# Wide attentions: inverse totals spread by DMA, maxima turned in fp32r, P V in one burst per head step

### What does this kernel compute?

```python
def _L3_attn_ref(x, Wq, Wk, Wv, Wo, bo):      # H, D = 16, 64; _L0 the same, without the mask
    ...
    scores = jnp.einsum('bhqd,bhkd->bhqk', q, k)
    causal = jnp.tril(jnp.ones((t, t), dtype=bool))
    scores = jnp.where(causal, scores, -jnp.inf)
    attn = jax.nn.softmax(scores / np.sqrt(D).astype(np.float32), axis=-1)
    ctx = jnp.einsum('bhqk,bhkd->bhqd', attn, v)
    ...
    return ctx @ Wo + bo
```

### Which lines change?

The inverse totals are no longer spread by TensorE and copied by ScalarE: the SP queue sends eight DMAs for each group, each of which copies one row of the inverse (128 floats) to 64 partitions. The maxima and the identity of the turn become fp32r tiles. Both key tiles of P V of a head step stand together, with `totals` ahead of them, and the reciprocal comes ahead of the first maxima of the step. The Q/K weights get three slots in place of two, and some scratch in the feature tile moves.

```diff
-    QR = 5
+    QR, WS = 5, 3
...
-        nm = tmp("neg_max", [P, 2, Q])
+        nm = tmp("neg_max", [P, 2, Q], F32R)
+        ident_r = tmp("ident_r", [P, P], F32R)
...
-        yg = core.h[:, 2 * S:3 * S].rearrange("p (q d) -> p q d", q=Q)
+        yg = core.h[:, 3 * S:4 * S].rearrange("p (q d) -> p q d", q=Q)
         rzb = core.h[:, 2 * S:3 * S]
-        more_sums = core.h[:, 0:S], core.h[:, 3 * S:4 * S]
+        more_sums = core.h[:, 0:S], core.h[:, S:2 * S]
         key_sums = lambda j: zs[:, j % 2, :] if j % 4 < 2 else more_sums[j % 2]
-        spread = core.h[:, S:2 * S].rearrange("p (q d) -> p q d", q=Q)
...
+                    sp.dma_start(wq_s[:, g % WS, :], wq[in_batch(g), :, :]).then_inc(wslot[g % WS].sem, 16)
+                    sp.dma_start(wk_s[:, g % WS, :], wk[in_batch(g), :, :]).then_inc(wslot[g % WS].sem, 16)
+
+                def spread_totals(g):
+                    sp.wait_ge(*z_inverse(g + 1))
+                    if g:
+                        sp.wait_ge(*ctx_made(g))
+                    for c in range(Q):
+                        for h in range(2):
+                            row = 32 * c + 16 * h
+                            sp.dma_start(rzb[half(h), c * P:(c + 1) * P], rz[row:row + 1, :].unsqueeze(1).broadcast_to([1, DV, P]))\
+                              .then_inc(z_spread.sem, 16)
+
+                for g in range(WS):
+                    load(g)
                 sp.dma_start(wo_sb[:], wo.rearrange("g f n -> f g n")).then_inc(loaded.sem, 16)
                 sp.dma_start(bo_sb[:], bo.broadcast_to([P, P])).then_inc(loaded.sem, 16)
-                for g in range(2, NG):
-                    sp.wait_ge(*w_split(g - 1))
-                    load(g)
+                sp.wait_ge(*w_split(1))
+                load(3)
+                for g in range(NG):
+                    if g + 4 < NG:
+                        sp.wait_ge(*w_split(g + 2))
+                        load(g + 4)
+                    spread_totals(g)
...
-                    pe.matmul(turned, nm[:, j % 2, :], core.ident[:], start=True, stop=True).then_inc(max_turned.sem, 1)
+                    pe.matmul(turned, nm[:, j % 2, :], ident_r[:], start=True, stop=True).then_inc(max_turned.sem, 1)
...
                     pe.wait_ge(*z_summed(2 * g + 2))
-                    pe.wait_ge(*ctx_made(g))
+                    pe.wait_ge(*z_inverse(g))
                     for h in range(2):
                         for c in range(Q):
                             mm = pe.matmul(z_ps[32 * c:32 * c + 32, 0:P], to_rows[:, h, :], key_sums(2 * g + h)[:, c * P:(c + 1) * P],
                                            start=h == 0, stop=h == 1, tile_position=(0, 32 * c), skip_group_check=True)
                     mm.then_inc(z_full.sem, 1)
-
-                def spread_totals(g):
-                    pe.wait_ge(*z_inverse(g + 1))
-                    for c in range(Q):
-                        mm = pe.matmul(z_ps[:, c * P:(c + 1) * P], spread[:, c, :], rz[:], start=True, stop=True)
-                    mm.then_inc(z_spread.sem, 1)
...
                         turn_max(j - 1)
+                    if has_v and chunk:
+                        totals(g)
                     if has_v:
                         times_v(g, chunk)
+                        times_v(g, chunk + 1)
                     if has_t:
                         scores_t(j - 1, 0)
                     if j < NJ:
                         scores(j, 1)
-                    if has_v and chunk:
-                        totals(g)
                     if has_t:
                         scores_t(j - 1, 1)
                     if j < NJ:
                         scores(j, 2)
-                    if has_v:
-                        times_v(g, chunk + 1)
                     if has_t:
                         scores_t(j - 1, 2)
-                    if has_v and chunk:
-                        spread_totals(g)
                     if j < NJ:
                         scores(j, 3)
...
-                def copy_totals(g):
-                    act.wait_ge(*z_spread(g + 1))
-                    if g:
-                        act.wait_ge(*ctx_made(g))
-                    if in_batch(g) == 1 and batch(g):
-                        act.wait_ge(*x_added(batch(g)))
-                    act.copy(rzb, z_ps[:]).then_inc(z_copied.sem, 1)
...
-                        for i in range(3):
+                        for i in range(Q):
                             exps(j - 1, i)
-                    if j % 2 == 0 and 4 <= j < 2 * NG + 4:
-                        copy_totals((j - 4) // 2)
-                    if 1 <= j <= NJ:
-                        exps(j - 1, 3)
...
                 def invert(g):
                     dve.wait_ge(*z_full(g + 1))
+                    if g:
+                        dve.wait_ge(*z_spread(128 * g))
                     dve.reciprocal(rz[:], z_ps[:, 0:P]).then_inc(z_inverse.sem, 1)
 
                 def normalise(g):
-                    dve.wait_ge(*z_copied(g + 1))
+                    dve.wait_ge(*z_spread(128 * (g + 1)))
                     dve.wait_ge(*o_full(g + 1))
...
+                    if ends:
+                        invert(g)
                     for i in range(Q):
                         if i == 3 and ends:
                             normalise(g)
...
                             maxima(j, i)
                         if j < NJ and t < NG and i in (1, 2):
                             (low_of_k if j % 2 else low_of_q)(2 * t + i - 1)
-                        if i == 0 and ends:
-                            invert(g)
```

More of the change, by code:

```diff
@@ L464, in wide_attention @@
     NG, NJ = B * G, B * HEADS
-    QR = 5
+    QR, WS = 5, 3
     (loaded, x_biased, bo_gated, q_full, k_full, q_high, k_high, q_made, k_made, s_full, neg_max, max_turned, max_placed,
-     probs_full, probs, masked, z_step, z_summed, z_full, z_inverse, z_spread, z_copied, o_full, ctx_made, y_full, y_gated, x_added,
+     probs_full, probs, masked, z_step, z_summed, z_full, z_inverse, z_spread, o_full, ctx_made, y_full, y_gated, x_added,
      w_high, w_split, cleared) = (signal(core, n) for n in (
          "loaded", "x_biased", "bo_gated", "q_full", "k_full", "q_high", "k_high", "q_made", "k_made", "s_full", "neg_max",
-         "max_turned", "max_placed", "probs_full", "probs", "masked", "z_step", "z_summed", "z_full", "z_inverse", "z_spread", "z_copied", "o_full",
+         "max_turned", "max_placed", "probs_full", "probs", "masked", "z_step", "z_summed", "z_full", "z_inverse", "z_spread", "o_full",
          "ctx_made", "y_full", "y_gated", "x_added", "w_high", "w_split", "b_cleared"))
-    wslot = [signal(core, "weights_slot0"), signal(core, "weights_slot1")]
-    CLEARS = 9
+    wslot = [signal(core, f"weights_slot{n}") for n in range(WS)]
+    CLEARS = 8
     Z_STEPS = Q if causal else Q - 1
@@ L478, in wide_attention @@
         psum = lambda name, shape: ctx.enter_context(nc.psum_tensor(f"{name}_{layer}", shape, F32))
-        wq_s, wk_s = tmp("wq_slot", [P, 2, P]), tmp("wk_slot", [P, 2, P])
+        wq_s, wk_s = tmp("wq_slot", [P, WS, P]), tmp("wk_slot", [P, WS, P])
         w_hi, w_lo = tmp("w_high", [P, 2, 2, P], F32R), tmp("w_low", [P, 2, 2, P], F32R)
@@ L526, in split @@
                 def split(g):
-                    s = g % 2
-                    pool.wait_ge(*wslot[s](32 * (g // 2) + 32))
+                    s, r = g % 2, g % WS
+                    pool.wait_ge(*wslot[r](32 * (g // WS) + 32))
                     if g >= 2:
@@ L531, in split @@
                     for m, w in enumerate((wq_s, wk_s)):
-                        last = pool.tensor_tensor(w_hi[:, s, m, :], w[:, s, :], core.zeros[:, 0:P], ALU.add)
+                        last = pool.tensor_tensor(w_hi[:, s, m, :], w[:, r, :], core.zeros[:, 0:P], ALU.add)
                     last.then_inc(w_high.sem, 1)
@@ L535, in split @@
                     for m, w in enumerate((wq_s, wk_s)):
-                        last = pool.tensor_tensor(w_lo[:, s, m, :], w[:, s, :], w_hi[:, s, m, :].bitcast(F32),
+                        last = pool.tensor_tensor(w_lo[:, s, m, :], w[:, r, :], w_hi[:, s, m, :].bitcast(F32),
                                                   ALU.subtract)
@@ L572, in _ @@
                 split(1)
-                pool.memset(spread, 0.0).then_inc(cleared.sem, 1)
+                pool.tensor_tensor(ident_r[:], core.ident[:], core.zeros[:, 0:P], ALU.add).then_inc(cleared.sem, 1)
                 pool.memset(to_rows[:], 0.0).then_inc(cleared.sem, 1)
                 pool.wait_ge(*cleared(2))
[L576 to L579, removed]
                 for h in range(2):
@@ L584, in _ @@
                 for h in range(2):
-                    pool.wait_ge(*cleared(7 + h))
+                    pool.wait_ge(*cleared(6 + h))
                     pool.memset(k_b[max_rows(h), h::2, :].bitcast(F32), 1.0).then_inc(cleared.sem, 1)
@@ L783, in _ @@
                     high_of_k(h, other).then_inc(k_high.sem, 1)
-                for j in range(NJ + 4):
```

(5 more changed lines are left out.)

### What does the profiler show before the change?

How to read it: one execution, slowest core, us unless ns; L and a number is a source line. 1 busy time by engine, 2 the same in 40 slices (tenths; PEclk the granted TensorE clock), 3 DMA queues, 4 the chain that set the end, 5 groups by cost and what they waited for, 6 DMA issues and landing times. The chain is left out here.

```text
span 2630.7 us, 38426 instructions
## 1 busy us (share of the span) xinstructions
PE 2164.1 (82%) x11900; PEld 1523.2 (58%) x11900; DVE 1781.1 (68%) x3566; ACT 1305.8 (50%) x2392; POOL 1035.3 (39%) x1853
## 2 busy tenths in 40 slices
PE   6699999995998799999599996489769999996052
PEld 5355555553776488888467774268546666665051
DVE  3476777665998477777499995569746766663333
ACT  3466666653787344444355554345546666653030
POOL 0566565652221433333122210034146666661415
PEclk8799999996999799999699997689879999996586
DMA  3000000001110000000121100034100000000072
GB/s 112 24 9 9 11 9 9 9 1 66 65 56 9 8 5 4 4 4 1 42 69 54 34 17 3 4 120 150 61 21 11 11 11 11 11 4 1 30 210 65
DMA packets 81289, 88.94 MB, mean 34 GB/s; under 512 B 16028, under 2 KB 64727, under 8 KB 80983
## 3 DMA queue, kind: packets, MB, share of 16 engines
q1 hardware_dynamic: 77816, 78.79, 9.6%
q0 software_dynamic: 3328, 8.33, 1.0%
HBM read 75.34 MB, written 11.80 MB: 33 GB/s over the span
## 5 line engine op out<-in xcount | busy, mean ns | idle before, releaser
L751 ACT ACTIVATE probs_t<-p_ps 128x512 f32<-128x512 f32 (+3 forms) x512 | 264.6, 518 | 215.2 <-PE p_ps L644 198.4
L802 DVE TENSOR_REDUCE neg_max<-s_ps 128x1 f32<-128x512 f32 (+3 forms) x512 | 295.7, 578 | 57.2 <-PE s_ps L627 32.1
L1872 DVE TENSOR_TENSOR a_low_e<-weighed_e,a_high_e 128x512 fp32r<-128x512 f32 (+1 forms) x324 | 269.5, 832 | 0.3
L655 PE MATMUL o_ps<-probs_t,v 128*64 128x512 f32 (+3 forms) x1024 | 234.8, 537 | 3.3 <-POOL probs_t L546 2.4
L79 PE MATMUL up_ps<-h_high_e,w_high_e 128*128 128x512 f32 (+1 forms) x520 | 209.6, 403 | 19.4 <-DVE h_low_e L1896 19.2
L1813 ACT CAST a_high_e<-weighed_e 128x512 fp32r<-128x512 f32 (+1 forms) x324 | 199.2, 615 | 51.6 <-DVE weighed_e L1867 50.1
L640 PE MATMUL p_ps<-q_parts,k_parts_a 128*128 128x512 f32 (+3 forms) x512 | 224.3, 438 | 0.5 <-ACT probs_t L751 0.4
L1245 ACT ACTIVATE probs_t<-p_ps 128x512 f32<-128x512 f32 (+3 forms) x256 | 111.3, 437 | 218.9 <-PE p_ps L1109 218.9
L1599 POOL TENSOR_TENSOR w_high_e<-w_slot_e,zeros 128x256 fp32r<-128x256 f32 (+3 forms) x49 | 74.6, 1523 | 365.3 <-PE up_ps L81 213.1
L81 PE MATMUL up_ps<-h_high_e,w_low_e 128*128 128x512 f32 (+1 forms) x520 | 206.8, 398 | 0.0
L80 PE MATMUL up_ps<-h_low_e,w_high_e 128*128 128x512 f32 (+1 forms) x520 | 206.6, 397 | 0.0
(11 more groups left out here) (317 smaller groups left out, 5407.4 us busy)
## 6 DMA issues: line engine op xcount, KB each, us to landing
g_slot_e<-g_rows SPq DMA_DIRECT2D x66, 512.0 KB, 3.8
wq_slot<-l_wq SPq DMA_DIRECT2D x80, 64.0 KB, 1.8
slots_in<-zeros SPq DMA_DIRECT2D x8, 512.0 KB, 7.4
wk_slot<-l_wk SPq DMA_DIRECT2D x64, 64.0 KB, 2.0
w_slot_e<-l_w SPq DMA_DIRECT2D x16, 256.0 KB, 2.9
se_xb<-slots_in SPq DMA_DIRECT2D x16, 256.0 KB, 3.1
se_w<-l_w SPq DMA_DIRECT2D x16, 256.0 KB, 3.5
slots_out<-se_y POOLq DMA_DIRECT2D x16, 256.0 KB, 3.2
```

Source lines behind the costliest of these rows:

```text
L655: mm = pe.matmul(o_ps[half(h), seen(c)], core.v[:, batch(g) * Q + c, f:f + DV], pt[:, j % 4, c, seen(c)], start=c == 0, stop=c == Q - 1, s ...
L751: act.activation(pt[:, j % 4, i, seen(i)], p_ps[:, i % 2, seen(i)], ACT.Exp).then_inc(probs.sem, 1)
L802: dve.tensor_reduce(nm[:, j % 2, i:i + 1], s_ps[:, i % 2, 0:keys(i)], AX_X, ALU.max, negate=True)\
L1872: dve.tensor_tensor(a_lo[:, u % 4, :], a_f[:, u % 4, :], a_hi[:, u % 4, :].bitcast(F32), ALU.subtract)\
```

### What were the times without the change?

| | |
|---|---|
| median of 3 runs | 2640.38 us (2634.82 to 2642.32) |
| the profiled execution | 2632.71 us, span 2630.7 us, granted clock 0.902 |
| whole span, busy | PE 2164.1, PEld 1523.2, VectorE 1781.1, ScalarE 1305.8, GpSimd 1035.3 us |
| layer 0 wide attention, 94 to 580 us (486) | PE 469.6, VectorE 340.6, ScalarE 305.7, GpSimd 287.8 us; PE clock 0.98 |
| layer 3 wide attention, 1944 to 2392 us (448) | PE 420.6, VectorE 297.0, ScalarE 268.7, GpSimd 281.1 us; PE clock 0.98 |
| one maxima over 128x512 | 0.69 us on VectorE |
| the reciprocal of 128x128 | 0.96 us on VectorE |

### What was expected?

TensorE was taken to set the pace, with even steps ending on VectorE. Gaining 24 us non-causal and losing 11 causal gave 13 us less, stretched to about 16 for burst and totals: 2624 us, range 2575 to 2675.

### Did it help?

Run time went up by 10.8%.

The changed kernel takes 2924.67 us (2921.85 to 2927.44) against 2639.93 us: a ratio of 1.108, 95% interval 1.106 to 1.110. It is 285 us slower; the forecast was 2624 us, with a range up to 2675.

A forecast was written before the change was run, and what follows sets the result against it.

The forecast's parts named there:

- the transfers, and not VectorE's own work, would end the wait of the even head step: Multiply in even steps: transfers land about 6.5 us from the turn, VectorE's own work arrives at 5.2 (non-causal) or 4.4 (causal).
- only 8.0 us in both layers: Even step: non-causal 8.31 to about 8.0 us, gain 0.3; causal 7.19 to about 8.0, loss 0.8.
- the term for the eight transfers: Even step, one queue: issue 0.33 us, about 0.37 to the next, landing 1.8; first issue at 2.0, landed about 6.5.
- The clock was put at nothing: TensorE in both wide attentions: the forecast's sum has no term for a lower clock behind a wait.
- The bad case that I named: Even step: eight transfers landing 1 us later cost 64 us in 64 pairs, about 2688 us; slower had chance 0.34.
- VectorE's own work would reach the multiply 5.2 us behind the turn in layer 0: Even step, non-causal layer: without the DMA wait, VectorE would reach the context multiply 5.2 us from the turn.
- The odd step's gain of 0.45 us from turn and burst: Odd step, TensorE alone the limit: fp32r turn 0.3 to 0.1 us, twice, and one P V burst saving about 0.25.
- taking four fp32 matmuls off TensorE is worth something once they are gone: TensorE, per pair of head steps: removing four fp32 matmuls that spread the inverse totals takes off about 0.9 us.

### Why was the prediction wrong?

The change replaces, in each group of two heads, four TensorE matmuls by eight transfers that VectorE waits for, and beside that makes the turn of the maxima fp32r, puts P V in one burst, and draws totals and reciprocal forward. I predicted 2624 us, 16 us faster; it took 2924.67 us against 2639.93, 285 us slower. A head step runs from one turn of the maxima to the next. The even ones end a group: totals, reciprocal, transfers, and the multiply of the context.

**The main cause is the wait for the eight transfers, which stands in series with the turn of the maxima, and the half clock that this wait leaves behind.** Four kernels give the parts:

| | us |
|---|---|
| all transfers sent, the multiply reads a constant and waits for none (the division is left out) | 2567.93 |
| the changed kernel with TensorE kept busy by spare matmuls through the wait | 2801.95 |
| the changed kernel, TensorE idle in the wait | 2924.67 |
| the changed kernel with the matmul spread in place of the transfers | 2578.52 |

The wait is worth 2801.95 - 2567.93 = 234 us, which agrees with VectorE's wait of 238.5 us in that trace (3.7 us per group). The clock is worth 2924.67 - 2801.95 = 123 us. Against both stand some 66 us gained elsewhere (2567.93 against 2634.47 us of before, measured beside it). The three parts come to 290 us by construction, which is 2924.67 against that 2634.47; the 285 us above is against 2639.93, another measurement of before. What checks them from outside is the trace. VectorE's wait bears out the first. For the second, the spare matmuls restored the clock to 1.00 from 0.85 in layer 0 and 0.83 in layer 3, the even steps kept their length (10.4 us), and only the odd steps behind the wait became shorter, from 9.11 to 6.77 us in layer 0 and from 7.84 to 5.99 us in layer 3 (medians).

Point by point:

- **That the transfers, and not VectorE's own work, would end the wait of the even head step:** right. That this step would still be only 8.0 us in both layers: wrong, its median is 10.4 us in both, 2.4 us too long, which over 64 groups makes 154 us. **The failed step is the term for the eight transfers.** I took the spacing of the issues and the time to landing from the weight loads, 0.37 us and about 1.9, which gave 4.6 us from the reciprocal's end to the last landing. Measured are 7.2 us (median of 64 groups), and the multiply starts 0.2 us later: 0.64 us from one issue to the next, and 2.7 us to land. With half the transfers the wait fell by 2.55 us per group, four spacings. With 64 different rows read in place of one row 64 times, landing was 1.9 us and issue still 0.60. The weight loads that I took as a measure stand alone or second in the queue. Right behind the eight transfers such a load takes 0.58 us to issue, where it took 0.33 before; the load behind that one takes 0.43 us, as in the kernel before. So an issue's time goes with what stands right ahead of it. Source and shape differ too.
- **The clock was put at nothing, and this step failed too.** I counted a wait as its own length. In the changed kernel TensorE sits idle 2.69 us before the turn, and for the next 6.1 us the granted clock is 0.50: the P V burst takes 3.68 us in place of 1.94, and a step that waits for nothing takes 9.34 us in place of 6.8. Nor would the right length of the transfers have saved the forecast. With four transfers in place of eight, the time from the reciprocal's end to the last landing is the 4.6 us that I had forecast for eight, and the even step of layer 3 is 7.85 us (median), near my 8.0. That kernel (it leaves out the inverse totals of half of the context) still took 2667.32 us in its single run, 43 above the forecast and 33 above before: in layer 3 the clock is 0.88 and the odd step 7.52 us, against 6.08 us in the kernel with the matmul spread. The Trainium skill, TensorE: Matmul & The Clock Gate, section "HAM oscillation — how this bites in real kernels", describes this pattern, a matmul kernel whose waits for DMA make each following burst start at half clock. The trace of the changed kernel agrees, with 0.50 for 6.1 us.
- **The bad case that I named** was the eight transfers landing 1 us later in each group, at 64 us for the 64 groups, 2688 us. Its rule of one for one is right: the multiply came about 2.7 us late (9.22 us behind the turn in place of 6.5), and 2624 + 64 x 2.7 = 2797 us, near the 2802 us of the kernel whose clock was held up. What it lacked was size, and the clock on top.
- **That VectorE's own work would reach the multiply 5.2 us behind the turn in layer 0:** wrong, though the transfers hid it. With the matmul spread it is 6.49 us. The burst and the totals ahead of it delay the scores that the second maximum reads, and VectorE waits 1.24 us for them.
- **The odd step's gain of 0.45 us from turn and burst:** somewhat high. With the matmul spread the medians fall from 7.12 to 6.78 us in layer 0 and from 6.34 to 6.08 us in layer 3, by 0.34 and 0.26. The even steps, which I had at 8.0 us, fall more in that kernel, from 8.32 to 7.82 and from 7.18 to 6.37 us.
- **That taking four fp32 matmuls off TensorE is worth something once they are gone:** hardly. With no wait for any transfer, and no division, the kernel is 10.6 us faster than with the matmul spread. In layer 0 the even step is 7.84 us in both; TensorE then waits 1.06 us, in place of 0.18, before the next projection for VectorE's low part of Q. The even step is set by one chain in both kernels: turn, totals and burst on TensorE, the scores behind them, and from there VectorE without a pause to the last maximum. The four matmuls, 0.81 us from the first one's start to the next instruction's and not the 0.9 us that I had, stand beside this chain, so the transfers had little to win and much to lose.

The change as a whole thus holds a gain of 56 us (2578.52 against 2634.47 us, ratio 0.979) and a loss six times as large. What stays open: why a transfer's issue takes 0.60 us behind another one, and how the 56 us divide among burst, turn and early totals, which were never run apart.

### What carries over to other kernels?

Before a matmul on the critical engine is replaced by transfers, take the whole latency of the row of transfers, number times spacing plus landing, from transfers like them (same source, same shape, same place behind others), and hold it against the time until the reader needs the data; moving few bytes in many small transfers is paid in issue. If the wait leaves TensorE idle for some microseconds in every period, add the stretch at half clock behind it, here half as much again as the wait itself (123 us for 234). And ask which chain sets the step: work taken off the busiest engine is worth little where it stands beside that chain, as the 10.6 us for 256 matmuls show.

### What did the runs show of the hardware?

- In the SP queue the first of the eight transfers takes 0.47 us to issue and each one behind another 0.60 us. A weight load takes 0.33 us alone, 0.43 us right behind another load, and 0.58 us right behind the eight. The Trainium skill, DMA: Bandwidth & Descriptors, section "Anatomy of one DMA — SWDGE (gpsimd) path", puts about 2.0 us of fixed cost on one transfer that GpSimd issues. These transfers are issued by the SP queue; here the time to landing was 1.9 us for a plain copy and 2.7 us for one row spread over 64 partitions.
- What idle time of TensorE costs in clock is not proportional to it. With half the transfers layer 0 kept 1.00 over 360 us, with a gap of about 1 us in each period. Layer 3 of the same kernel had 0.88, with an average wait of 1.9 us at the turn (58.8 us in 31 waits) beside one of 1.0 us; one wait of 1.68 us was followed by 4 us at 0.60.
- 512 transfers of 32 KB between partitions, a DMA share of 0.20 in layer 0 and 0.24 in layer 3, slowed nothing by an amount that shows. With them and without them, VectorE's maxima over 512 columns take 682 ns, ScalarE's exponentials 598 ns and the P V burst 1.94 us.
